# Thirteen small embedding tables looked up by matmul in a recommendation tower

### What does this kernel compute?

```python
e = jnp.stack([tbl_0[ids[:, 0]], ..., tbl_23[ids[:, 23]]], axis=1)   # (1024, 24, 16)
# CIN: three layers, Ws = W0 (576x64), W1, W2 (1536x64)
Xk = e
for W in Ws:
    Wr = W.reshape(24, Xk.shape[1], 64)
    Xk = jnp.einsum('bfd,bhd,fho->bod', e, Xk, Wr)
    outs.append(Xk.sum(axis=2))
z = jnp.concatenate(outs, axis=1)
h = jnp.concatenate([z, dense_ctx], axis=1)
h = jnp.maximum(h @ W_top1 + b_top1, 0.0)
h = jnp.maximum(h @ W_top2 + b_top2, 0.0)
y = h @ W_top3
```

### What does the change do?

The 13 tables of 1,000 or 1,250 rows are no longer gathered. Each is loaded whole onto 125 partitions, 8 or 10 rows to a partition, and the ids of all 128 samples are loaded broadcast onto 125 partitions. VectorE makes a one-hot matrix (partition by sample) for each such feature: a clamp of the id to the partition's first and last row and a comparison with the id. A matmul with it puts, for each sample, the 8 or 10 rows of the right partition into PSUM; VectorE multiplies them by a mask made from the id modulo 8 or 10 and sums over the rows into `embedded`. Eleven gathers are left. The splits take eight features each (three of them in place of six). The conversion of the selection matrices moves from VectorE to ScalarE. `keep_warm` reads a tile of ones set by GpSimd; 8 such matmuls run after the broadcast ids have landed and 12 (before: 28) after the look-ups, and the wait on the gathers ahead of them is gone.

```diff
+SMALL_ROWS = P - 3
+SMALL_BANKS = ((8, (1, 2, 3)), (8, (10, 13, 16, 23)), (10, (4, 6, 17)), (10, (9, 15, 21)))
+SMALL_RUNS = (((1, 3, 1),), ((10, 3, 3), (23, 1, 1)), ((4, 2, 2), (17, 1, 1)), ((9, 3, 6),))
+SMALL = tuple(f for _, features in SMALL_BANKS for f in features)
+LARGE = tuple(f for f in range(FEATURES) if f not in SMALL)
+LARGE_OF = tuple(tuple(f for f in LARGE if f // QUAD == i) for i in range(QUADS))
+SMALL_MAX = 10
+MASK_STEPS = 6
+TO_INTEGER = 1.5 * 2 ** 23
+WARM_UP = 12
...
-        embedded_rest = sb("embedded_rest", [P, 2, QUAD * DIM])
+        embedded_rest = sb("embedded_rest", [P, QUAD_PAIRS, 2 * QUAD * DIM])
...
+        small_banks = [x2_ps[:, 0], x2_ps[:, 1], x1_ps[:, 0], x1_ps[:, 1]]
...
+            engine.wait_ge(gathered[i], 16 * len(LARGE_OF[i]))
+            banks = [n for n, (_, features) in enumerate(SMALL_BANKS) if any(f // QUAD == i for f in features)]
+            engine.wait_ge(small_selected, sum(len(runs) for runs in SMALL_RUNS[:max(banks) + 1]))
...
             sp.dma_start(ids_sb[:], ids).then_inc(ids_loaded, 16)
+            sp.dma_start(ids_all.rearrange("p b f -> p (b f)"),
+                         ids.rearrange("b f -> (b f)").unsqueeze(0).broadcast_to([SMALL_ROWS, SAMPLES * FEATURES])
+                         ).then_inc(ids_all_loaded, 16)
+            for n, (rows, features) in enumerate(SMALL_BANKS):
+                for k, f in enumerate(features):
+                    sp.dma_start(small_tables[n][:, k, :], tables[f].rearrange("(p t) d -> p (t d)", t=rows)
+                                 ).then_inc(small_loaded, 16)
             sp.dma_start(ident[:], identity).then_inc(select_loaded, 16)
...
+            for n, rows in enumerate((8, 10)):
+                nc.gpsimd.iota(part_ends[:, n], [[rows - 1, 2]], base=0, channel_multiplier=rows,
+                               allow_small_or_imprecise_dtypes=True).then_inc(ramps_made, 1)
+            nc.gpsimd.iota(row_in_part[:], [[1, SMALL_MAX]], base=0, channel_multiplier=0,
+                           allow_small_or_imprecise_dtypes=True).then_inc(ramps_made, 1)
+            nc.gpsimd.memset(warm[:], 1.0).then_inc(warm_ready, 1)
             pool.wait_ge(ids_loaded, 16)
-            for f in range(FEATURES):
+            for f in LARGE:
                 nc.gpsimd.indirect_dma_start(
                     out=embedded[:, f, :], out_offset=None, in_=tables[f],
                     in_offset=bass.IndirectOffsetOnAxis(ap=ids_sb[:, f:f + 1], axis=0),
-                ).then_inc(gathered[f // 2], 16)
+                ).then_inc(gathered[f // QUAD], 16)
...
-            def keep_warm(n):
+            def keep_warm(n, bank):
 
                 for _ in range(n):
-                    nc.tensor.matmul(x1_ps[:, 0], ident_bf16[:, 0], select_tile[:].rearrange("p f h -> p (f h)")[:, 0:BANK],
-                                     start=True, stop=True)
+                    nc.tensor.matmul(bank, warm[:, 0:P], warm[:], start=True, stop=True)
+
+            def look_up(n):
+
+                rows, features = SMALL_BANKS[n]
+                pe.wait_ge(one_hot_made, sum(len(runs) for runs in SMALL_RUNS[:n + 1]))
+                for k in range(len(features)):
+                    mm = nc.tensor.matmul(small_banks[n][:, k * rows * DIM:(k + 1) * rows * DIM], one_hot[n][:, k, :],
+                                          small_tables[n][:, k, :], start=True, stop=True)
+                mm.then_inc(small_made, 1)
 
             def transpose_parts():
 
-                pe.wait_ge(pads_cleared, 1)
-                pe.wait_ge(parts_made, QUADS)
+                pe.wait_ge(pads_cleared, 2)
+                pe.wait_ge(parts_made, QUAD_PAIRS)
...
+            pe.wait_ge(warm_ready, 1)
+            pe.wait_ge(ids_all_loaded, 16)
+            keep_warm(8, spread_ps[:, 0, 0])
+            pe.wait_ge(small_loaded, 16 * len(SMALL))
+            for n in range(len(SMALL_BANKS)):
+                look_up(n)
+            keep_warm(WARM_UP, spread_ps[:, 0, 0])
             pe.wait_ge(select_ready, 1)
-            pe.wait_ge(gathered[2 * QUADS - 4], 32)
-            keep_warm(WARM_UP)
             transpose_parts()
-            keep_warm(3)
+            keep_warm(3, x1_ps[:, 0])
...
+            def mask_parts():
+
+                dve.wait_ge(ramps_made, 3)
+                dve.wait_ge(ids_loaded, 16)
+                for n, rows in enumerate((8, 10)):
+                    nc.vector.tensor_scalar(ids_mod[:, n], ids_sb[:], 1.0 / rows, (1.0 - rows) / (2.0 * rows),
+                                            ALU.mult, ALU.add).then_inc(small_step, 1)
+                dve.wait_ge(small_step, 2)
+                nc.vector.tensor_scalar(ids_mod[:], ids_mod[:], TO_INTEGER, None, ALU.add).then_inc(small_step, 1)
+                dve.wait_ge(small_step, 3)
+                for n, rows in enumerate((8, 10)):
+                    nc.vector.tensor_scalar(ids_mod[:, n], ids_mod[:, n], TO_INTEGER, -float(rows),
+                                            ALU.subtract, ALU.mult).then_inc(small_step, 1)
+                dve.wait_ge(small_step, 5)
+                nc.vector.tensor_tensor(ids_mod[:], ids_mod[:], ids_sb[:].unsqueeze(1).broadcast_to([P, 2, FEATURES]),
+                                        ALU.add).then_inc(small_step, 1)
+                dve.wait_ge(small_step, MASK_STEPS)
+                for n, (rows, features) in enumerate(SMALL_BANKS):
+                    k = 0
+                    for first, count, stride in SMALL_RUNS[n]:
+                        of = ids_mod[:, n // 2, first:first + (count - 1) * stride + 1:stride]
+                        nc.vector.tensor_tensor(
+                            part_masks[n][:, k:k + count], of.unsqueeze(2).broadcast_to([P, count, rows]),
+                            row_in_part[:, 0:rows].unsqueeze(1).broadcast_to([P, count, rows]), ALU.is_equal)
+                        k += count
+
+            def ids_of(first, count, stride):
+                return ids_all[:, :, first:first + (count - 1) * stride + 1:stride].rearrange("p b f -> p f b")
+
+            def make_one_hot(n):
+
+                rows, features = SMALL_BANKS[n]
+                done = MASK_STEPS + sum(len(runs) for runs in SMALL_RUNS[:n + 1])
+                k = 0
+                for first, count, stride in SMALL_RUNS[n]:
+                    first_row, last_row = (part_ends[0:SMALL_ROWS, n // 2, e:e + 1] for e in range(2))
+                    nc.vector.tensor_scalar(one_hot[n][:, k:k + count], ids_of(first, count, stride), first_row, last_row,
+                                            ALU.max, ALU.min).then_inc(small_step, 1)
+                    k += count
+                dve.wait_ge(small_step, done)
+                k = 0
+                for first, count, stride in SMALL_RUNS[n]:
+                    nc.vector.tensor_tensor(one_hot[n][:, k:k + count], one_hot[n][:, k:k + count],
+                                            ids_of(first, count, stride), ALU.is_equal).then_inc(one_hot_made, 1)
+                    k += count
+
+            def select_small(n):
+
+                rows, features = SMALL_BANKS[n]
+                shape = [P, len(features), rows, DIM]
+                dve.wait_ge(small_made, n + 1)
+                nc.vector.tensor_tensor(
+                    masked[n], small_banks[n][:, 0:len(features) * rows * DIM].rearrange(
+                        "p (k t d) -> p k t d", t=rows, d=DIM),
+                    part_masks[n][:].unsqueeze(3).broadcast_to(shape), ALU.mult).then_inc(small_masked, 1)
+                dve.wait_ge(small_masked, n + 1)
+                k = 0
+                for first, count, stride in SMALL_RUNS[n]:
+                    nc.vector.tensor_reduce(embedded[:, first:first + (count - 1) * stride + 1:stride, :],
+                                            masked[n][:, k:k + count].rearrange("p k t d -> p k d t"),
+                                            mybir.AxisListType.X, ALU.add).then_inc(small_selected, 1)
+                    k += count
+
+            def split(j):
+
+                quads = slice(2 * QUAD * j, 2 * QUAD * (j + 1))
+                whole = embedded[:, quads, :].rearrange("p (h f) d -> p h f d", h=2)
+                rest = embedded_rest[:, j].rearrange("p (h f d) -> p h f d", h=2, d=DIM)
+                rows = embedded_parts[:, :, j, 0:2 * PART_ROWS].rearrange("p d (h t f) -> p h t f d", h=2, t=PARTS)
+                parts = [rows[:, :, t] for t in range(PARTS)]
+                done = 3 * j
+                wait_embedded(dve, 2 * j)
+                wait_embedded(dve, 2 * j + 1)
                 nc.vector.tensor_copy(parts[0], whole).then_inc(rest_step, 1)
                 dve.wait_ge(rest_step, done + 1)
                 nc.vector.tensor_tensor(rest, whole, parts[0], ALU.subtract).then_inc(rest_step, 1)
...
-            dve.wait_ge(select_loaded, 48)
-            nc.vector.tensor_copy(ident_bf16[:], ident[:].unsqueeze(1).broadcast_to([P, COPIES, P]))
```

(74 more changed lines are left out.)

### What did one profiled run look like?

One profiled execution on the slowest core, in us unless ns is written; L12 is line 12 of the kernel. 1 busy time (PEld: TensorE's weight loads), 2 busy tenths in 40 slices (PEclk: granted clock), 3 DMA queues, 4 the chain that ended last, 5 costly groups with the idle time before them and its releaser, 6 DMA issues.

```text
span 98.8 us, 1079 instructions; the slowest of 8 cores (97.0 to 98.8 us)
## 1 busy us (share of the span) xinstructions
PE 65.9 (67%) x398; PEld 27.1 (27%) x399; DVE 46.4 (47%) x75; ACT 27.1 (27%) x55; POOL 44.7 (45%) x43
## 2 busy tenths in 40 slices
PE   0000000000059999999998899999999999967992
PEld 0000000000023347323212121222235244636980
DVE  0005523551414143384669886649877279011030
ACT  5000010010101013584595748400420101053131
POOL 0477777777777800380000029999999000000000
PEclk9999999999999999999999999999999999999999
DMA  1799991000000003500000000000000000000000
GB/s 19 84 272 213 238 265 26 7 7 7 7 7 7 7 3 95 64 0 0 10 0 0 0 0 0 0 0 0 0 0 7 0 0 0 0 3 0 7 0 0
DMA packets 5703, 3.34 MB, mean 34 GB/s; under 512 B 3425, under 2 KB 5234, under 8 KB 5698
## 3 DMA queue, kind: packets, MB, share of 16 engines
q1 hardware_dynamic: 4928, 3.08, 14.3%
q0 software_dynamic: 768, 0.20, 2.0%
q10 hardware_dynamic: 2, 0.00, 0.0%
HBM read 3.08 MB, written 0.20 MB: 33 GB/s over the span
## 4 chain that ended last, share of the span: by engine, by line
PE 52%; issue 18%; DVE 13%; DMA 9%; POOL 3%; ACT 3%; DVEq 0%
PE x_ps L411 20%; DMA embedded<-in_tbl,ids_sb 6%; PE x_ps L366 5%; PE spread_ps L376 4%; POOL embedded L268 3%; PE spread_ps L357 3%; PE x_ps L445 3%; DVE embedded_parts L586 3%; DVE products L609 3%; PE x_ps L347 3%; DVE embedded_parts L584 3%; DMA ids_sb<-in_ids 3%; PE spread_ps L335 2%; DVE embedded_parts L580 2%; DVE embedded_rest L582 2%
## 5 line engine op out<-in xcount | busy, mean ns | idle before, releaser
L325 PE MATMUL x_ps<-select_tile,ident_bf 128*128 128x512 bf16 x34 | 10.7, 476 | 28.4 <-DMA embedded<-in_tbl,ids_sb 28.3
L268 POOL DMA_INDIRECT embedded<-in_tbl,ids_sb x24 | 23.8, 991 | 10.3 <-issue 7.0
L609 DVE TENSOR_TENSOR products<-spread_ps,x_twice 128x1024 f32<-128x1024 f32 x20 | 23.6, 1220 | 8.1 <-PE spread_ps L376 8.0
L411 PE MATMUL x_ps<-products,w_sb 128*64 128x512 f32 x80 | 20.2, 608 | 0.6 <-DVE products L609 0.6
L291 POOL TENSOR_TENSOR pool_products<-pool_spread,x_twice 128x1024 f32<-128x1024 f32 x4 | 9.4, 2358 | 14.6 <-ACT pool_spread L663 14.6
L325 PEld LDWEIGHTS x_ps<-select_tile,ident_bf 128*128 128x128 bf16 x35 | 4.0, 117 | 34.0 <-issue 31.9
L580 DVE CAST embedded_parts<-embedded 128x64 bf16<-128x64 f32 x6 | 2.0, 338 | 16.2 <-DMA embedded<-in_tbl,ids_sb 16.2
L600 DVE TENSOR_TENSOR squares<-squares,spread_ps 112x1024 f32<-112x1024 f32 (+2 forms) x6 | 7.3, 1220 | 4.5 <-PE spread_ps L357 3.1
L663 ACT ACTIVATE embedded_df<-embedded 128x64 f32<-128x64 f32 x6 | 2.2, 360 | 23.7 <-DMA embedded<-in_tbl,ids_sb 23.7
L281 POOL TENSOR_TENSOR block_x<-grouped_x,mask 128x1536 f32<-128x1536 f32 x2 | 5.7, 2834 | 6.4 <-DMA grouped_x<-x_groups 6.4
L663 ACT ACTIVATE squares<-x_ps 112x512 f32<-112x512 f32 (+2 forms) x12 | 6.5, 592 | 4.0 <-PE x_ps L347 4.0
(11 more groups left out here) (73 smaller groups left out, 71.2 us busy)
## 6 DMA issues: line engine op xcount, KB each, us to landing
top_sb<-in_top SPq DMA_DIRECT2D x1, 512.0 KB
w_sb<-in_w SPq DMA_DIRECT2D x5, 96.0 KB
select_f_sb<-in_select_f SPq DMA_DIRECT2D x1, 448.0 KB
embedded<-in_tbl,ids_sb POOLq DMA_INDIRECT x24
w_sb<-in_w SPq DMA_DIRECT2D x1, 384.0 KB
top_z<-in_top SPq DMA_DIRECT2D x1, 256.0 KB
select_g_sb<-in_select_g SPq DMA_DIRECT2D x1, 192.0 KB
x_groups<-embedded_df SPq DMA_DIRECT2D x1, 192.0 KB
```

The source lines that it names most:

```text
L268: nc.gpsimd.indirect_dma_start(out=embedded[:, f, :], out_offset=None, in_=tables[f], in_offset=bass.IndirectOffsetOnAxis(ap=ids_sb[:, f:f ...
L325: nc.tensor.matmul(x1_ps[:, 0], ident_bf16[:, 0], select_tile[:].rearrange("p f h -> p (f h)")[:, 0:BANK], start=True, stop=True)
L411: mm = nc.tensor.matmul(x2_ps[u * HIDDEN:(u + 1) * HIDDEN, c, :], w1_sb[:, t % 2, t // 2, :], of_q[:, a, :], start=(q == order[0] and a == ...
L609: nc.vector.tensor_tensor(products[:, n % RING], slot_of(c, q, u), x1_twice[:, c, u].unsqueeze(1).broadcast_to([P, 2, BANK]), ALU.mult).th ...
```

### How long did it take before?

| what | value |
|---|---|
| measured time, median of 3 | 99.94 us (99.84 to 99.98) |
| time of the profiled execution | 100.71 us |
| span in the profile, slowest core | 98.8 us |
| TensorE matmul busy | 65.9 us (67%) |
| VectorE busy | 46.4 us (47%) |
| ScalarE busy | 27.1 us (27%) |
| GpSimd busy | 44.7 us (45%) |
| HBM read | 3.08 MB |

### What did the forecast say?

Up to the transposes at 37.5 us, GpSimd's issue of gathers was taken as the bound. 99.9 us, less 6.5 for earlier transposes, plus 1.8 for TensorE's slow start, gave 95.2 us, range 92.4 to 98.6.

### Faster or slower?

Change in run time: +8.6%.

The changed kernel takes 108.57 us (median of 4, 108.14 to 109.36) against 99.96 us before (median of 4); the ratio is 1.086, with a 95% interval of 1.080 to 1.092. The forecast was 95.2 us.

What follows compares the result with a forecast made beforehand.

Steps and rivals of the forecast that it cites:

- The gathers leave the critical path: GpSimd's gather issue before the transposes: eleven gathers issued by about 17.3 us, 16 us sooner, a gain not all kept.
- The added loads come at the 240 GB/s of the kernel before: Loads ahead of everything else: 1.5 MB ids and 0.9 MB tables take 10 us; layer 1's weights land near 18 to 19 us.
- The start of the transposes: After the last split: transposes start near 31 us, 6.5 us earlier than in the kernel before.
- VectorE's one-hots take about 5 us: VectorE before the weights' add: 3,328 elements at 1.2 ns, about 5 us with starts, made by 14 us.
- Mask and sum take 5.5 us, each split of eight features 2.1 us: VectorE after the weights' add: 3,712 elements, 5.5 us, to about 24.5; three splits of some 2.1 us each, to about 31.
- TensorE idles for 10 us and starts slow: TensorE after 12 fillers ending near 20 us: idles about 10 us; about 1.7 us more in transposes and first spreads.
- The final sum: Whole kernel: 99.9 us, less 6.5 for earlier transposes, plus 1.8 for TensorE's slow start, gives 95.2 us.
- The strongest way to a slower time: Broadcast load at half rate, gathers landing after 34 us, serial splits and slow TensorE: 101 us; no separate chance given.
- A slower kernel: Whole kernel: the outcome that the change makes it slower, chance 0.07, against 0.91 faster and 0.02 same.

### Why was the prediction wrong?

The main cause of the measured outcome: the two new kinds of load, the broadcast ids and the 13 tables, have 125 partitions as their outer dimension and kept only a third to a half of the DMA engines' capacity busy. In the changed kernel the engines were 0.37 to 0.53 busy at 98 to 145 GB/s from 6 to 22 us, where the kernel before had 1.05 at 232 to 257 GB/s while its loads ran; the packets of the ids were under way five at a time on 125 partitions and mostly sixteen at a time on 128. With the ids alone broadcast to 128 partitions the kernel took 102.85 us and not 108.57, and the transposes started 6.5 us sooner, though it moved more bytes. With each table also loaded as 112 and 13 partitions (the 13 on ScalarE's queue) it took 100.42 us and the transposes started 8.6 us sooner. The second cause is the clock of TensorE, worth 2.6 us.

- **The gathers leave the critical path, and GpSimd is done by about 17 us.** Right: the last of 11 was issued by 16.5 us (24 by 34.5 us before), and nothing waited for them. The spacing of 1.24 us in the sum was that of the second to fourth gather; over all 24 it was 1.30 us (3.7 to 33.6 us), which changes nothing here.
- **The added loads come at the 240 GB/s of the kernel before: 10 us for 2.4 MB, the ids by about 9 us, the weights by 19 us.** This is the step that failed. The ids came at about 129 GB/s and landed at 16.3 us, and the mirrored weights of layer 1, which VectorE adds in program order ahead of mask and sum and which were issued behind ids and tables, landed at 30.6 us. A rate read from transfers of other shapes was carried over to loads of 125 partitions. The start of the transposes, forecast at 31 us, became 43.6 us.
- **VectorE's one-hots take about 5 us.** Wrong, 9.8 us: 384 elements took 1.23 us because the ids are read at every 24th word; read from neighbouring words they took 0.48 us. Here it cost almost nothing, because the last one-hot ended at 26.0 us and the tables had landed at 25.5; with the loads on 128 and on 112 and 13 partitions the weights' add started as the last one-hot ended, so it was the next limit.
- **Mask and sum take 5.5 us, each split of eight features 2.1 us.** Right in size: 6.1 us (30.97 to about 37.05) and 6.4 us for three splits (37.05 to 43.46).
- **TensorE idles for 10 us and starts slow, 1.7 us.** Right in kind, too small. It idled 10.5 us, the granted clock fell to 0.50, the 1.2 GHz level, the transposes took 4.04 us and not 2.13, and the stretch to the first matmul with layer 1's weights 2.6 us more. That the idle time came out as forecast is luck: the filler matmuls, put at 20 us, ended at 33.0, and the transposes were late by nearly as much. With 56 fillers in place of 12 the clock stayed at 1.00 and that stretch took 5.9 us in place of 8.6, though the surplus fillers held up the transposes and only 1.1 us came back. The final sum also adds 1.8 us for this step where its own working gives 1.7. The Trainium skill, page "TensorE: Matmul & The Clock Gate", section "Wait — 56ns, not 53.3ns?", has matmuls of 512 columns 427 ns apart at 1.2 GHz and 216 ns at 2.4 GHz; the trace agrees nearly in the times, with 446 ns for the first eight fillers (3.57 us) and 229 ns for the twelve later ones (2.75 us), but the profile's granted clock reads 1.00 in both stretches, so it does not show the lower level for the first eight.
- **The strongest way to a slower time: the broadcast at half the rate, the gathers late behind it, 101 us.** Its first half is what happened. It was priced by the wrong consumer: the gathers landed 3.7 to 6.2 us after their issue, in time, while the weights queued behind the ids and tables on the same queue were what VectorE waited for. A slower kernel had been given a chance of 7%.

The loss adds up: 6.1 us by late transposes and 2.7 us by what follows them give the 8.8 us between the spans. With ids on 128 partitions, each table loaded as 112 and 13 partitions, and 44 fillers, the kernel took 98.39 us, ratio 0.984 (0.980 to 0.988) to the kernel before. So the idea does pay, by 1.6% and not by the 4.7% forecast. What holds it at that is VectorE's one-hots and, behind them, the mirrored weights that come after 2.5 MB of ids and tables: with the one-hots cut to 4.8 us, by reading the ids from neighbouring words, VectorE waited 3.4 to 5.0 us for weights that landed at 18.2 to 22.5 us, depending on the core, and two executions took 98.72 and 97.82 us. How much an earlier place in the queue for those weights would give was not tried.

### What carries over to other kernels?

When a change adds loads, look at their outer dimension before pricing them at the rate of the existing ones; here a broadcast made 128 partitions wide in place of 125 gave 5.7 us, and the tables split into 112 and 13 partitions, the 13 issued from a second queue, another 2.4 us. Follow every load that is queued behind the new ones to its consumer, since that wait, and not the new data, may end last, as it did here. A removed bottleneck that leaves TensorE idle before its main work needs its filler sized again, against the new start of that work, and a surplus of filler costs too: the 56 fillers above ended 2.1 us after the work that they were to bridge.

### What did the runs show of the hardware?

- Loads with 125 partitions outermost kept the DMA engines 0.37 to 0.53 busy at 98 to 145 GB/s, with gathers beside them in part; the ids' packets of 12,288 bytes were under way five at a time. The ids on 128 partitions came at 0.81 to 0.85 and 202 to 206 GB/s, mostly sixteen packets at a time; with the tables as 112 and 13 too, the share was 0.93 to 1.10 at 207 to 265 GB/s.
- A DMA issue on SyncE's queue can itself stand for long: one took 10.48 us in the changed kernel, while the ids ahead of it were coming, and the 13 table issues 19.4 us, 13.7 us with the ids on 128 partitions, and 8.9 us with the tables as 112 and 13 too.
- VectorE read int32 words 96 bytes apart at 3.2 ns each (1.23 us for 384) and neighbouring ones at 1.25 ns (0.48 us).
- After idle gaps of TensorE of 2.3 to 2.4 us the 16 transposes took 3.3 to 3.8 us on four cores, whose granted clock fell to a mean of 0.57 to 0.74 from 34 to 38 us, and 2.1 us at a granted clock of 1.00 on two others with gaps of the same length, in one execution.
